# The first expert's weight split on VectorE alone, and one early Gelu activation on ScalarE

**Profiler page.** One profiled execution on the slowest core, in us unless ns is written; L12 is line 12 of the kernel. 1 busy time (PEld: TensorE's weight loads), 2 busy tenths in 40 slices (PEclk: granted clock), 3 DMA queues, 4 the chain that ended last, 5 costly groups with the idle time before them and its releaser, 6 DMA issues.

```text
span 1199.6 us, 24365 instructions
## 1 busy us (share of the span) xinstructions
PE 1033.9 (86%) x6849; PEld 801.3 (67%) x6903; DVE 770.4 (64%) x1688; ACT 497.9 (42%) x955; POOL 368.7 (31%) x381
## 2 busy tenths in 40 slices
PE   3779899797898979989883299999999999999996
PEld 1546565564655646566543189898989898898995
DVE  5966766776767777787325275757575757556553
ACT  1034444344343444434450055454445444544542
POOL 3000102103012040210222544545454545454542
PEclk9779999998999999989896599999999999999998
DMA  7241020210202112020001232333232323322211
GB/s 232 53 136 25 22 71 3 53 36 16 77 4 53 36 24 69 4 62 28 21 19 35 86 98 42 73 68 102 39 102 39 101 37 72 74 35 33 42 31 15
DMA packets 51415, 65.02 MB, mean 54 GB/s; under 512 B 10592, under 2 KB 40098, under 8 KB 51092
## 3 DMA queue, kind: packets, MB, share of 16 engines
q1 hardware_dynamic: 35364, 46.30, 12.8%
q0 software_dynamic: 15984, 17.86, 9.2%
HBM read 33.91 MB, written 18.02 MB: 43 GB/s over the span
## 4 chain that ended last, share of the span: by engine, by line
PE 63%; DVE 17%; issue 8%; DMA 4%; ACT 4%; SPq 2%; DVEq 1%; POOL 1%; ACTq 0%; POOLq 0%
PE S L1488 13%; PE PV L1510 7%; PE S L1510 7%; PE S L1289 6%; PE PV L1340 6%; PE T L1306 5%; PE T L1229 4%; DVE nmax L842 3%; PE T L1319 3%; PE M L1229 3%; PE M L1364 2%; PE M L1260 2%; PE S L1291 2%; DMA out<-yrow,slot_now 2%; PE M L1372 1%
## 5 line engine op out<-in xcount | busy, mean ns | idle before, releaser
L632 ACT ACTIVATE prob<-T 128x512 f32<-128x512 f32 x320 | 189.1, 598 | 262.0 <-PE T L1306 260.2
L842 DVE TENSOR_REDUCE nmax<-S 128x1 f32<-128x384 f32 (+3 forms) x352 | 208.7, 635 | 72.1 <-PE S L1291 70.9
L1488 PE MATMUL S<-W,xgT 128*128 x852 | 217.5, 404 | 9.5 <-DVE xgT L1165 8.5
L1289 PE MATMUL S<-KS,Q 128*128 128x384 f32 (+3 forms) x512 | 165.9, 387 | 38.5 <-DMA Q<-qlo 18.7
L1306 PE MATMUL T<-Q,K 128*128 128x384 f32 (+3 forms) x512 | 188.0, 437 | 10.1 <-DMA Q<-mT 10.1
L725 ACT ACTIVATE hTs<-hT 128x512 fp32r<-128x512 f32 x142 | 88.7, 624 | 251.4 <-DVE hT L1193 251.4
L1488 PEld LDWEIGHTS S<-W,xgT 128*128 128x128 f32 x852 | 156.9, 190 | 44.7 <-issue 13.7
L574 POOL DMA_INDIRECT out<-yrow,slot_now x71 | 114.8, 1617 | 168.7 <-DVE yrow L1182 158.1
L1193 DVE TENSOR_TENSOR hT<-T,biasT 128x512 f32<-128x512 f32 x142 | 91.3, 684 | 115.8 <-PE T L1229 115.8
L492 POOL TENSOR_TENSOR rstd<-veps,minus_half 128x4 f32<-128x4 f32 x16 | 16.4, 1027 | 422.6 <-DVE veps L757 422.6
L1289 PEld LDWEIGHTS S<-KS,Q 128*128 128x128 f32 x512 | 105.4, 209 | 49.5 <-issue 27.1
(11 more groups left out here) (156 smaller groups left out, 1380.1 us busy)
## 6 DMA issues: line engine op xcount, KB each, us to landing
raw<-in_L_ffn_W SPq DMA_DIRECT2D x16, 1024.0 KB, 4.9
Q<-qhi SPq DMA_DIRECT2D x128, 64.0 KB, 2.0
xres<-in_L_attn_x SPq DMA_DIRECT2D x8, 512.0 KB, 4.6
Q<-qlo SPq DMA_DIRECT2D x64, 64.0 KB, 2.0
out<-xres SPq DMA_DIRECT2D x8, 512.0 KB, 2.9
xn_rows<-xh SPq DMA_DIRECT2D x8, 512.0 KB, 2.9
xg<-xn_rows,tok_now POOLq DMA_INDIRECT x71
out<-yrow,slot_now POOLq DMA_INDIRECT x71
```

The source lines that it names most:

```text
L632: act.activation(prob[:, k, :], TT[k % 2][:, :], ACT.Exp).then_inc(exps, 1)
L842: dve.tensor_reduce(nmax[:, qt, h:h + nh], S[n % 3][:, 0:nh * w].rearrange("p (h w) -> p h w", h=nh), AX.X, ALU.max, negate=True).then_inc ...
L1289: pe.matmul(S[n % 3][:, w * i:w * i + w], QQ[par][:, h // 2, P * qt:P * qt + P], KS[h % 2][:, 0:w], start=True, stop=True)
L1488: last = pe.matmul(S[c][:, :], xgT[par][rows][:, P * k:P * k + P], Wf[:, bass.ds(2 * WE * half + WE * part + F * k + 512 * c, 512)], start ...
```

**Old kernel.**

| what | value |
|---|---|
| time, median of 3 runs | 1198.85 us (1198.70 to 1201.46) |
| profiled execution: time, span | 1201.34 us, 1199.6 us |
| granted TensorE clock, mean of the core | 0.951 |
| busy: PE, PEld, DVE, ACT, POOL | 1033.9, 801.3, 770.4, 497.9, 368.7 us |
| PE busy from 640 to 660, from 660 to 680, from 680 to 700 us | 5.97, 0.50, 15.12 us |
| DVE busy from 660 to 680 us | 6.84 us |
| load of one half of an expert's weights (1024 KB), issue to landing | 4.9 us |

**Computes.**

```python
x = x + attention(layernorm(x))
x = x + ffn(layernorm(x))

def ffn(x):
    scores = xf @ Wr + br
    _, top_idx = top_k(scores, 2)
    router_weights = softmax(where(mask, scores, -inf))
    h = gelu(einsum('td,edp->etp', xf, W1) + b1[:, None, :])     # 8 experts, 256 -> 1024
    y = einsum('etp,epd->etd', h, W2) + b2[:, None, :]           # 1024 -> 256
    out = einsum('te,etd->td', router_weights, y)
```

**Change tried.** GpSimd's part of the first expert's split is taken out, and VectorE makes all 2048 columns of each low part. The counts that TensorE and SyncE wait for drop by one, as each low part is now finished by one engine. ScalarE makes one Gelu of a single column, whose result nothing reads, once the last routing step is done and ahead of its wait for the table.

```diff
@@ SyncE
                 for m in range(2):
-                    sp.wait_ge(w_lo[m], e + 1)
+                    sp.wait_ge(w_lo[m], e)
                     weights(e, m)
@@ GpSimd
-            def split(m, count, half):
-
-                pool.wait_ge(w_hi[m], count)
-                split_low(pool, m, POOL_COLS, half).then_inc(w_lo[m], 1)
-
-            split(0, 1, 0)
-            split(1, 1, 0)
             pool.wait_ge(table, TABLE)
@@ ScalarE
+            act.wait_ge(table, 1)
+            act.activation(gex[:, 0:1], gsum[:, 0:1], ACT.Gelu_apprx_tanh)
             act.wait_ge(table, TABLE)
             high_xgT(0, 0)
@@ VectorE
             dve.wait_ge(exps, GROUPS * T_BANKS * B)
-            split(0, 1, 0, VECTOR_COLS)
-            split(1, 1, 0, VECTOR_COLS)
+            split(0, 1, 0, slice(0, HALF))
+            split(1, 1, 0, slice(0, HALF))
             dve.wait_ge(rows_in, 16)
@@ TensorE
-                pe.wait_ge(w_lo[0], e + 2)
+                pe.wait_ge(w_lo[0], e + 1)
...
-                pe.wait_ge(w_lo[1], e + 2)
+                pe.wait_ge(w_lo[1], e + 1)
```

More of the change, by code:

```diff
@@ L61 @@
 UNROLL = 6
-POOL_PART = 1280
 PREP = 15
@@ L392, in layer @@
         Wf = W[:, :, :, :].rearrange("p a b w -> p (a b w)")
-        VECTOR_COLS, POOL_COLS = slice(POOL_PART, HALF), slice(0, POOL_PART)
         block = ctx.enter_context(nc.Block())
```

**Forecast.** It took the list read to set the table stage's end. Savings of 0.47 us (ids_f copy) and about 0.3 us (less traffic), the rest 0, made -0.8 us: 1198.0 us, 8 times in 10 between 1194.5 and 1201.5 us.

**Outcome.** New time over old: 1.0037, so close to no change.

The changed kernel took 1206.44 us (median of 8 runs, 1205.49 to 1209.09), and the kernel before, run beside it, 1201.48 us (median of 8, 1198.70 to 1205.77). The ratio is 1.0037, with a 95% interval of 1.0022 to 1.0053: slower, by 4.4 us by the ratio (the two medians lie 4.96 us apart). The changed kernel's profiled span is 1203.7 us.

What follows compares the result with a forecast made beforehand.

Steps and rivals of the forecast that it cites:

- VectorE's added 2.7 us: Table stage: VectorE's low parts take 2.29 instead of 0.96 us each; split ends 8 us before the list lands, costing nothing.
- less traffic: List read or row gather: about 0.3 us saved as the second expert's loads move to about 664 and 667 us.
- The strongest way to a slower time: Weight loads at 664 to 672 us wait some 4 us behind list writes and read: about 1203 us; slower's chance 0.12.
- VectorE's first copy out of the list (`ids_f`): Table stage, after the list read: 0.47 us of its 0.68 us is a wait for GpSimd's split and goes.
- The early Gelu: Before the first Gelu: moves a 1.28 us table load, hidden behind ScalarE's wait for VectorE's hT; effect 0.
- GpSimd's split might have slowed the list read: Table stage: possible further gain outside the sum; 3 us would give about 1195 us; chance of faster 0.19.

**Why the prediction was wrong.**

The prediction put the changed kernel at 1198.0 us, 0.8 us under the kernel before: it counted VectorE's longer split as free and the earlier weight loads as a small gain. It was 8.4 us too low. Of these, 2.6 us come from its base, 1198.85 us as the median of three runs, where eight runs gave 1201.48 us; the rest is the change, which lost time instead of saving it.

The main cause: the split of the first expert's weights (into a rounded high part and a low part, `raw` less the high part), moved to VectorE, disturbed the writes of the expert lists, which GpSimd issues at that very time and for which the whole table stage, between attention and experts, waits. It did so in two ways. VectorE's longer work held up the last two DMA issues with which GpSimd writes the lists by 2.4 us (the last one took 2.74 instead of 0.96 us), and the second expert's weight loads, which could start 10 us sooner because GpSimd's late part was gone (at 663.0 instead of 673.4 us), made the last list write land 2.9 us later behind its issue. Together that is 5.3 us, against 0.7 us that the change saved along the same way, from the first list issue to the second block of the expert stage. A slower first product of the expert stage (+0.54 us) makes the sum +5.1 us; 4.4 us were measured, with a ratio of 1.0037 (1.0022 to 1.0053). When the changed kernel's low parts, and with them the loads, were put behind the issue of the list read, the kernel came back to the level of the kernel before (0.9990, 0.9978 to 1.0003).

Point by point:

- VectorE's added 2.7 us were to cost nothing, since its split ends 8 us before the list of token numbers (`ids_r`) is read back. This is the step that failed. The slack was judged by when the result is needed, and not by what the work does to the engine beside it. The last list issue, 0.96 us before, took 2.74 us beside the second low part. With the loads held until the list read had landed, it took 2.73 us still, and it ended 0.83 us after the low part did; with the low parts moved away it took 0.96 us. The other 0.62 us are the issue before it: it ran from 661.81 to 664.25 us, beside the end of the first low part (to 663.00 us) and the cast of the second high part behind it (662.92 to 664.14 us), and ended 0.11 us after that cast.
- The list read or a row gather was to meet less traffic once the second expert's loads had moved forward: 0.3 us saved. These two parts did become 0.16 and 0.12 us shorter, though single executions of the old order differ by as much (0.24 us in the read between two of them). What failed is that the sum looked at the place that the loads left and had nothing for the place to which they went. With two loads of the same weights added to the kernel before at 665.6 us, and nothing else changed, the lists landed 6.13 instead of 2.88 us after the last issue, and the kernel was 1.0022 times as long (1.0011 to 1.0034).
- The strongest way to a slower time was that the loads run across the last list writes and the list read and hold them up by 4 us, 1203 us. That was half of the cause, and a slower time got too small a chance, 0.12. That its 4 us came near the measured 4.4 is luck: the loads gave 2.9 us, and VectorE's 2.4 us were not in it. The list read did not suffer (6.80 us from issue to landing, 6.97 before), since it was issued at 673.1 us, after the loads; the list writes did.
- VectorE's first copy out of the list (`ids_f`) was to lose 0.47 us, read as a wait for GpSimd's split beside it. Right: 0.68 us became 0.22, and it took 0.68, 0.72 and 0.93 us in the three profiles with GpSimd's split and 0.22 us in the five without.
- The early Gelu was to move a table load that was hidden: 0. Right: with the Gelu alone in the kernel before, the ratio was 0.9990 (0.9976 to 1.0004), and ScalarE waited 1.98 instead of 0.68 us for VectorE ahead of its first real Gelu.
- GpSimd's split might have slowed the list read, by up to 3 us. It did so by no more than about 0.2 us: 6.80 us without it against 6.97 with it.

The Trainium skill, SBUF — State Buffer, section "Who interferes with whom", says that a VectorE instruction with two inputs in SBUF contends with a GpSimd instruction that reads SBUF. The trace agrees: the low part has two such inputs, and the issue beside it took 2.73 us with no load on the way, against 0.96 us alone. The same section infers that such an instruction does not hold up the making of descriptors for a GpSimd DMA; here, with an indirect DMA, whose row numbers too stand in SBUF, the issue was held up, by these same two numbers. Which of its accesses waited, the trace does not show. For the landing, DMA: Bandwidth & Descriptors of the Trainium skill, section "Queues, rings and completion order", says that a DMA engine takes turns between its queues packet by packet. By that the list writes are delayed by the loads but not kept out until both end. The trace agrees: with the two loads added to the kernel before, the last list packets had moved by 671.7 us and the loads' packets moved until after 673.7 us.

What stays open: the changed kernel with its loads held until the first gather measured 1.0045 (1.0029 to 1.0060), though its parts add up to 2.1 us over the kernel before, a ratio of 1.0018. In its profile, the slowest of its seven runs, the rest lies in the attention stage, which the edit does not touch. For the changed kernel and the other five experiments the sum of the parts lies within the interval measured. The +0.54 us of the first product is not explained either: it took 5.44 to 5.48 us in the three profiles with VectorE's whole low parts beside the list writes and 4.34 to 4.94 us in the other five, and no run here shows why.

**What to carry to other kernels.**

Work with slack at its end is free only if it also leaves alone what runs beside it: look at what the other engines do in the stretch into which it moves, above all at GpSimd while it issues DMAs that the path waits for. A buffer that comes free earlier starts its next load earlier; ask which awaited small transfer that load will then meet, and tie its start to the landing of that transfer rather than to the buffer alone, and then look at the next awaited transfer too: held until the list read had landed, the loads lengthened the experts' first gather of token rows from 2.83 to 5.25 us. When a whole-kernel time scatters by as much as the effect, cut the changed stretch into parts by its start times and compare those.

**What was not expected of the hardware.**

- Two loads of 1024 KB on SyncE's queue delayed small GpSimd-issued transfers in three places: the list writes by 2.9 to 3.3 us, the experts' first gather of token rows from 2.83 to 5.25 us, the list read (with a longer issue of 2.0 us in it) from about 7 to 11.0 us. Not every overlap costs: with the low parts behind the list read's issue the loads went out at 674.92 and 677.12 us, and yet the read then under way took 7.17 us and the first gather, issued at 680.98 us, 2.74 us. That gather's packets moved from 682.6 us and the delayed one's (issued at 680.90 us) from 684.8 us, each time as the loads' packets ran out; what decides how long a transfer waits is not shown further.
- VectorE's casts held up GpSimd's indirect issues too: in the kernel before, two list issues took 1.73 and 1.82 us beside a cast of 128x2048 and ended 0.83 us after it, against 0.96 to 1.04 us alone.
- A bare semaphore increment of GpSimd behind a DMA issue was seen by VectorE 0.2 us before that issue began; one tied to a memset, which ran when the 1.84 us of the issue were over, came after it.
- The first product of the expert stage, after TensorE had stood nearly still for over 20 us, took 4.34 to 5.48 us in eight profiles. In the kernel before it took 4.94 us at a mean granted clock of 0.59, in the changed one 5.48 us at 0.50, the lower of the two levels (1.2 GHz), throughout. What set this is not settled.
